# Decoder layer: second layernorm in the attention loop, transposes on TensorE, cross-attention tail on other banks, new order on every engine

**Profile.** The page is one execution under the profiler, slowest core; times in us unless marked ns, Lnnn a source line. Parts: engine busy times, 40 slices in busy tenths (PEclk is TensorE's granted clock), DMA queues, the critical chain, the costliest instruction groups (busy, mean ns, idle before and its releaser), DMA issues.

```text
span 2928.3 us, 48311 instructions
## 1 busy us (share of the span) xinstructions
PE 2532.3 (86%) x14288; PEld 1320.1 (45%) x14288; DVE 2095.2 (72%) x3905; ACT 1655.6 (57%) x4022; POOL 1431.8 (49%) x1067
## 2 busy tenths in 40 slices
PE   0899999999999986888888888888888888888884
PEld 0444444444444433444444444444444444444442
DVE  7767767767767764677677777677677677677674
ACT  3556656656656653556556556556556556556553
POOL 0576776776776761334344344344344344344342
PEclk9999999999999998999999999999999999999997
DMA  4355555555556544010010010010010010010010
GB/s 181 82 130 143 128 128 144 129 126 146 129 123 149 128 107 179 22 58 29 29 57 29 29 57 29 29 57 29 29 57 29 29 57 29 29 57 29 29 43 15
DMA packets 378344, 222.23 MB, mean 76 GB/s; under 512 B 342720, under 2 KB 344000, under 8 KB 378304
## 3 DMA queue, kind: packets, MB, share of 16 engines
q1 hardware_dynamic: 378304, 221.73, 27.3%
HBM read 104.24 MB, written 33.55 MB: 47 GB/s over the span
## 4 chain that ended last, share of the span: by engine, by line
PE 26%; DVE 18%; issue 11%; ACT 6%; DVEq 1%; POOL 0%; ACTq 0%; DMA 0%; POOLq 0%; SPq 0%
PE bq L1672 8%; PE bk L1589 7%; DVE qmax L1313 4%; DVE qsum L1328 3%; DVE qe L1321 3%; DVE amax L1350 2%; PE bu L1656 2%; PE ba L1656 2%; ACT kexp L1122 2%; DVE kneg L1338 2%; PE ba L1700 1%; PE bt L1610 1%; ACT gm L1178 1%; ACT code L1152 1%; DVE stats L1271 1%
## 5 line engine op out<-in xcount | busy, mean ns | idle before, releaser
L482 ACT ACTIVATE prob<-prob,negmax 128x128 f32<-128x128 f32 x1024 | 395.5, 388 | 48.1 <-DVE negmax L575 48.1
L1037 POOL TENSOR_TENSOR qe<-qe,qinv 128x512 f32<-128x512 f32 x256 | 265.4, 1042 | 295.1 <-DVE qinv L1332 295.1
L1338 DVE TENSOR_REDUCE kneg<-bk 128x1 f32<-128x1024 f32 x128 | 156.4, 1222 | 281.3 <-PE bk L1589 281.3
L431 POOL TENSOR_TENSOR prob_lo<-prob,prob_hi 128x1024 f16<-128x1024 f32 x128 | 272.6, 2130 | 115.2 <-ACT prob_hi L491 115.2
L423 POOL TENSOR_TENSOR prob<-prob,rsum 128x512 f32<-128x512 f32 x256 | 260.8, 1040 | 120.4 <-DVE rsum L585 117.0
L1134 ACT ACTIVATE qe<-qe,x_scale_q 128x512 f32<-128x512 f32 x256 | 181.1, 721 | 239.5 <-DVE qe L1321 239.3
L1589 PE MATMUL bk<-cx,x_wk 128*128 128x512 f32 x512 | 272.3, 658 | 44.8 <-ACT kexp L1122 44.8
L1122 ACT ACTIVATE kexp<-bk,kneg 128x1024 f32<-128x1024 f32 x128 | 144.3, 1127 | 264.8 <-DVE kneg L1338 264.8
L491 ACT CAST prob_hi<-prob 128x1024 f16<-128x1024 f32 x128 | 133.4, 1042 | 238.9 <-POOL prob L423 238.9
L1631 PE MATMUL ba<-kext,cxt 128*128 128x512 f32 x512 | 257.9, 595 | 1.1 <-ACT kext L1129 1.1
L734 PE MATMUL acc<-wqkv_hi,xnt_hi 128*128 128x512 f16 x512 | 197.4, 386 | 63.0 <-DMA xnt_lo<-xn_lo 63.0
(11 more groups left out here) (184 smaller groups left out, 6083.9 us busy)
## 6 DMA issues: line engine op xcount, KB each, us to landing
xa<-x SPq DMA_DIRECT2D x32, 512.0 KB, 4.3
xres<-x SPq DMA_DIRECT2D x32, 512.0 KB, 3.4
x_dram<-x SPq DMA_DIRECT2D x32, 512.0 KB, 3.0
x_x<-x_dram SPq DMA_DIRECT2D x32, 512.0 KB, 4.2
cx<-ctx SPq DMA_DIRECT2D x32, 512.0 KB, 5.0
x_res<-x_dram SPq DMA_DIRECT2D x32, 512.0 KB, 5.3
out<-y SPq DMA_DIRECT2D x32, 512.0 KB, 2.9
stage_qkv<-wqkv_t SPq DMA_DIRECT2D x8, 768.0 KB, 11.9
```

Of the source, the lines that this page charges most:

```text
L431: nc.gpsimd.tensor_tensor(prob_lo[:, pair, :].rearrange("q k t -> q (k t)"), prob[:, pair, :, :].rearrange("q k g t -> q (k g t)"), prob_h ...
L482: last = nc.scalar.activation(prob[:, k, g, :], prob[:, k, g, :], ACT.Exp, bias=negmax[:, k, g:g + 1], accum_out=psums[:, k, g:g + 1])
L1037: nc.gpsimd.tensor_tensor(e, e, qinv[:, r, :].unsqueeze(2).to_broadcast([P, XH, XD]), ALU.mult).then_inc(S["q_norm"], 1)
L1338: nc.vector.tensor_reduce(kneg[:, j:j + 1], bk[:, :, :], AX.XY, ALU.max, negate=True).then_inc(S["k_max"], 1)
```

**Starting point.**

| what | us |
|---|---|
| median of 3 runs | 2932.95 |
| the profiled execution's own time | 2930.22 |
| its span in the profile | 2928.3 |
| TensorE busy | 2532.3 (86%) |
| VectorE busy | 2095.2 (72%) |
| ScalarE busy | 1655.6 (57%) |
| GpSimd busy | 1431.8 (49%) |

**Computes.**

```python
# x, ctx: (32, 128, 1024) fp32
x = x + attn(layernorm(x))            # 32 heads, 8 kv heads, head size 32, rope, causal, 128 tokens
x = x + xattn(layernorm(x), ctx)      # linear attention over (1024 columns, 128 channels), 8 heads of 64
x = x + ffn(layernorm(x))             # int8-coded SwiGLU, 1024 -> 512 -> 1024

# attn
attn = softmax(where(causal, q @ k.T / sqrt(32), -max)); out = (attn @ v) @ Wo.T
# xattn: softmax of qh over the head's 64 channels, of kh over the 1024 columns
context = einsum('bhdn,bhen->bhde', kh, vh); out = einsum('bhde,bhdn->bhen', context, qh)
out = Wo @ out + bo; out = out / norm(out over 128 channels) * g * sqrt(128)
# ffn: codes = round(x * inv_smooth / scale), scale = row maximum / 127; gate and up; silu; codes again; down
```

**Patch.** The probabilities are no longer split: one fp32 tile is transposed on TensorE, in groups of four 128x128 blocks, through two of the score banks, and ScalarE copies each group out; attending is 8 fp32 matmuls in place of 24 fp16 ones. xn is transposed on TensorE too, and split behind the transposes (ScalarE the high half, VectorE the low one). The second layernorm is taken at the end of the attention loop, one pipeline step later, from the x1 in SBUF; its two fp16 halves go to DRAM and the second stage loads them. In the second stage the tail uses the two banks of the transposes (`tail = bt`), with the column sums of squares on one of them. The order of steps changes on every engine. Cut to its core:

```diff
@@ attention: GpSimd, ScalarE
-            def prob_low(c, p):
...
-                nc.gpsimd.tensor_tensor(prob_lo[:, pair, :].rearrange("q k t -> q (k t)"),
...
-            def prob_high(c, p):
...
+            def prob_out(c, k):
+                if counts(2 * c - 1 + k // NJ):
+                    act.wait_ge(s_av, 2 * c - 1 + k // NJ)
+                act.wait_ge(s_pt, 8 * c + k + 1)
+                nc.scalar.copy(probt[:, k, :], scores[:, 2 + k % 2, :]).then_inc(s_pte, 1)
+            def xnt_high(b, h):
...
+                nc.scalar.copy(xnt_hi[:, 4 * h:4 * h + 4, :].rearrange("p k t -> p (k t)"), acc[h][:, :]).then_inc(s_xhi, 1)
@@ attention: VectorE
+            def xnt_low(b, h):
...
+            def ln2_statistics(g):
+                dve.wait_ge(s_x1, 2 * g + 2)
+                for h in range(2):
+                    nc.vector.bn_stats(stats2[:, h, :], x1[:, h * BANK:(h + 1) * BANK]).then_inc(s_ord2, 1)
+            def ln2_rows(g):
...
+                nc.vector.tensor_scalar(xn2[:, :], x1[:, :], mom2[:, 0:1], rstd2[:, 0:1], ALU.subtract,
+                                        ALU.mult).then_inc(s_xn2, 1)
@@ attention: TensorE
+            def transpose_xn(b, h, front):
...
+                for k in range(4):
+                    at_k = (4 * h + k) * P
+                    last = nc.tensor.transpose(acc[h][:, k * P:(k + 1) * P], xn[:, at_k:at_k + P], id32[:, :])
+            def transpose_prob(c, k):
+                if k < 2:
+                    pe.wait_ge(s_masked, 8 * c + 8)
+                else:
+                    pe.wait_ge(s_pte, 8 * c + k - 1)
+                pe.wait_ge(s_norm, 8 * c + k + 1)
+                for g in range(NG):
+                    last = nc.tensor.transpose(scores[:, 2 + k % 2, g * P:(g + 1) * P], prob[:, k, g, :], id32[:, :])
+                last.then_inc(s_pt, 1)
             def attend(e, n):
...
-                for a, w in ((0, 0), (1, 0), (0, 1)):
-                    for j in range(NJ):
-                        k = NJ * n + j
-                        last = nc.tensor.matmul(acc[2 + n][DH * j:DH * j + DH, :], v[:, a, k * DH:(k + 1) * DH], probt[:, w, k, :],
-                                                start=(a == 0 and w == 0), stop=(w == 1))
+                for j in range(NJ):
+                    k = NJ * n + j
+                    last = nc.tensor.matmul(acc[2 + n][DH * j:DH * j + DH, :], v[:, k * DH:(k + 1) * DH], probt[:, k, :],
+                                            start=True, stop=True)
@@ attention: TensorE's order, behind score(c, 0)
+                if back: attend(e, 0)
+                project_q(i, 0); score(c, 1); attend(e, 1); project_q(i, 1)
+                transpose_prob(c, 0); transpose_prob(c, 1)
+                project_kv(i, soft)
+                transpose_prob(c, 2); transpose_prob(c, 3); transpose_rope(i, 0); transpose_rope(i, 1); transpose_prob(c, 4)
+                output_projection(e, 0, soft)
+                transpose_prob(c, 5); transpose_prob(c, 6); transpose_xn(i + 1, 0, front); transpose_xn(i + 1, 1, front)
+                transpose_rope(i, 2); transpose_prob(c, 7); output_projection(e, 1, soft)
@@ second stage
+        tail = bt
             def query_project(b, s):
                 if s == 0:
-                    pe.wait_ge(S["xn_low"], b + 1)
-                if s < 2:
-                    if counts(2 * b - 1 + s):
-                        pe.wait_ge(S["xt_ready"], 2 * b - 1 + s)
-                else:
-                    if counts(8 * b + s - 1):
-                        pe.wait_ge(S["q_taken"], 8 * b + s - 1)
+                    pe.wait_ge(S["xn_loaded"], 16 * (b + 1))
+                if counts(8 * b + s - 1):
+                    pe.wait_ge(S["q_taken"], 8 * b + s - 1)
             def query_transpose(b, s):
+                if s == 0:
+                    if counts(2 * b):
+                        pe.wait_ge(S["xt_ready"], 2 * b)
@@ second stage: TensorE's order, from heads(b) on
+  heads; context_transpose 0; key_project 0; query_transpose 4; context_transpose 1; code_transpose 0
+  query_transpose 5; attended 0; key_project 1; query_transpose 6; feed gate; query_transpose 7; code_transpose 1
+  key_project 2; feed up; attended 1; key_project 3; inter_transpose; squares; down 0, 1; row_norms 0, 1
```

More of the change, by code:

```diff
@@ L68, in phase_attention @@
 def phase_attention(nc, d, shared, x1_dram, batches):
+    xn2_dram = shared["xn2_dram"] = nc.dram_tensor("xn2_dram", (batches, P, 2 * E), FP16, kind="Internal").ap()
     ctx = ExitStack()
@@ L96, in phase_attention @@
         prob = sb("prob", [P, 8, NG, P])
-        prob_hi = sb("prob_hi", [P, 8, NG * P], FP16)
-        prob_lo = sb("prob_lo", [P, 8, NG * P], FP16)
-        probt = sb("probt", [P, 2, 8, NG * P], FP16)
+        probt = sb("probt", [P, 8, NG * P])
         stage_o = ([prob[:, 2 * k:2 * k + 2, :, :].rearrange("p a g t -> p (a g t)") for k in range(KC // 2)]
-                   + [probt[:, k // 2, 4 * (k % 2):4 * (k % 2) + 4, :].rearrange("p a t -> p (a t)").bitcast(FP32)
-                      for k in range(KC // 2)])
+                   + [probt[:, 2 * k:2 * k + 2, :].rearrange("p a t -> p (a t)") for k in range(KC // 2)])
         with ExitStack() as stage_ctx:
@@ L120, in phase_attention @@
             s_u = stage_ctx.enter_context(nc.semaphore("u_full"))
-            s_w = [[stage_ctx.enter_context(nc.semaphore(f"weights_loaded{n}_{k}")) for k in range(KC)] for n in range(2)]
+            s_w = [stage_ctx.enter_context(nc.semaphore(f"weights_loaded{k}")) for k in range(KC)]
+            s_wo_in = stage_ctx.enter_context(nc.semaphore("output_weights_loaded"))
             s_const = stage_ctx.enter_context(nc.semaphore("constants_loaded"))
@@ L310, in phase_attention @@
         s_exp = sem("exp_done")
-        s_rinv = sem("sums_inverted")
         s_rsum = sem("rsum_ready")
         s_norm = sem("prob_ready")
-        s_phi = sem("prob_high")
-        s_plo = sem("prob_low")
-        s_pt = [sem(f"probt_landed{p}") for p in range(4)]
+        s_pt = sem("probt_full")
+        s_pte = sem("probt_ready")
         s_av = sem("av_full")
@@ L321, in phase_attention @@
         s_x1 = sem("x1_ready")
+        s_ord2 = sem("ln2_order")
+        s_var2 = sem("variance2_ready")
+        s_rstd2 = sem("rstd2_ready")
+        s_ln2 = sem("rstd2_scaled")
+        s_xn2 = sem("xn2_ready")
+        s_x2hi = sem("xn2_high")
+        s_x2lo = sem("xn2_low")
+        s_x2st = sem("xn2_stored")
         block = ctx.enter_context(nc.Block())
         def walk(eng, run, weights=None):
-            run(-1, True, True, False, False, False)
+            run(-1, True, False, False, False, False)
             if weights:
                 weights()
[L329 to L332, removed]
+            run(0, True, True, False, False, False)
+            run(1, True, True, True, False, False)
+            run(2, True, True, True, True, False)
+            with eng.Fori(3, batches - 1) as i:
                 run(i, True, True, True, True, True)
[L334 to L337, removed]
+            run(batches - 1, False, True, True, True, True)
+            run(batches, False, False, True, True, True)
+            run(batches + 1, False, False, False, True, True)
+            run(batches + 2, False, False, False, False, True)
         @block.sync
@@ L380, in store, with run @@
                 sp.dma_start(x1_dram[bass.ds(e, 1), :, :].rearrange("o p e -> (o p) e"), x1[:, :]).then_inc(s_store, 16)
-            def run(i, more, ln, front, soft, back):
-                c, e = i - 1, i - 2
+            def run(i, ln, front, soft, back, post):
+                c, e, g = i - 1, i - 2, i - 3
+                if ln:
+                    load_x(i + 1)
                 if back:
                     load_residual(e)
[L386 to L395, removed]
+                if post:
+                    store_xn2(g)
                 if back:
                     store(e)
-            load_x(0)
             walk(sp, run)
             sp.wait_ge(s_store, 16 * batches)
+            sp.sem_inc(s_passed_sp, 1)
+            sp.wait_ge(s_x2st, 16 * batches)
             sp.sem_inc(s_passed_sp, 1)
@@ L437, in rstd_pow, with run @@
                 nc.gpsimd.tensor_tensor(rstd[:, :], moments[:, 1:2], minus_half[:, :], ALU.pow).then_inc(s_rstd, 1)
[L439 to L446, removed]
+            def run(i, ln, front, soft, back, post):
+                c, e, g = i - 1, i - 2, i - 3
                 if soft:
                     normalise(c, 0)
-                    normalise(c, 1)
                 if ln:
@@ L518, in k_out, with xn2_high, run @@
                 nc.scalar.copy(kt[:, :, :].rearrange("p n t -> p (n t)"), acc[3][:, 0:NN * P]).then_inc(s_qka, 1)
[L520 to L526, removed]
-                c, e = i - 1, i - 2
+            def xnt_high(b, h):
+                if counts(b):
+                    act.wait_ge(s_kv, b)
+                act.wait_ge(s_xnt, 2 * b + h + 1)
```

(137 more changed lines are left out.)

496 lines of the change are left out of this document (219 added, 277 removed).

**Effect.** Run time went down by 3.7%.

The kernel after takes 2825.41 us (median of 4 runs, 2824.28 to 2830.53) against 2933.95 us before (4 runs): a ratio of 0.9633, 95% interval 0.9617 to 0.965. It is faster by 108.5 us, where 36 us slower was forecast.

The account below looks back on a forecast made before the run. TensorE was taken to bound both stages, with about 250 us of waits in the second. Attention loop 138 us longer, second stage 102 us shorter: 2933 + 138 - 102 = 2969 us, range 2860 to 3040.

Parts of the forecast that it names:

- the gain of the second stage: Cross attention and feed-forward loop: 3.2 us of TensorE's 8 us of waits a batch saved, 102 us in all.
- TensorE's own work there: Second stage: TensorE's work was claimed unchanged; only waits would shrink.
- VectorE's layernorm time, partly on the path: Second stage: loses layernorm statistics, 1.3 us, and rows, 0.8 us of VectorE a batch, partly on the path.
- the query projections that no longer wait for the tail: Second stage: query projections stop waiting for the previous batch's tail; no separate size given.
- the new order, which "may save some" of the 60 us: Second stage: new order may save some of the 60 us in which transposes waited for ScalarE's copies.
- The named way to the other side: Second stage: freed query banks and new order end 200 of 250 us of waits, about 2870 us; faster: chance 0.35.
- one term of the wrong sign: Attention loop: attending, from 24 fp16 matmuls to 8 in fp32, estimated to give 0.5 us a batch back.
- Transposes on the engine that sets the loop's end: Attention loop: 32 transposes of probabilities and 8 of xn on TensorE add 4.6 to 5.8 us a batch.
- The forecast's own bounds: Attention loop: transposes cost 4.6 to 5.8 us a batch, from 0.114 to 0.146 us per fp32 128x128 transpose.
- That the DMA transposes and GpSimd's splitting had not set the loop's end: Attention loop: removing DMA transposes and most GpSimd splitting gains nothing, since TensorE set its end.

**Why the prediction was wrong.**

**The main cause of the outcome is the new order of steps in the second stage (cross attention and feed-forward).** With the second layernorm moved and the tail on the query banks in both, the old order took 54.45 us a batch and 3092.98 us in all, the new order 46.83 us and 2840.55 us. That is 252 us, against 156 us that the attention loop lost. (The new order here includes another bank for the column sums of the norms, which was not changed alone.) With neither the order nor the banks of after, moving the layernorm alone left the batch at 54.45 us, where it had been 54.46 us.

**The step that failed: the gain of the second stage, put at 3.2 us of TensorE's 8 us of waits a batch, 102 us in all.** It was 8.1 us a batch and 256 us in all. The total of the waits was read correctly from the profile: 7.7 us of idle time a batch. After, 1.8 us are left. The forecast took two fifths of them without working out which waits the new order ends: it named only those for ScalarE's copies of transposed keys (47.1 us in 22 batches, 1500 to 2700 us) and for the tail (6.0 us), and left out those for feed-forward codes (50.0 us), for key exponentials (26.2 us), for copies of transposed queries (25.0 us) and for the second codes (15.0 us). All of them went. In TensorE's old list these steps stand ahead of others that the new list takes first: the first code transposes, for one, now stand behind the heads, both context transposes and a key projection. That this is what ended the waits is shown for the copies of transposed keys and queries, whose waits return when the first half of TensorE's list alone is put back (36.2 and 21.5 us in 24 batches); for the others it is read from the lists.

**The forecast also put the change of TensorE's own work there at nothing, and its busy time fell by 2.2 us a batch, from 46.7 to 44.5 us for the same matmuls.** That is some 70 of the 256 us. Part of it is the clock: before, 9 of 23 batches are 1.5 us longer than the others and have a mean granted clock of 0.97, the others 1.00, which is 0.6 us a batch. In one of the longer ones, the key projection behind a wait of 0.96 us took 3.40 us, in place of 1.88 us, at a granted clock of 0.50. The rest comes with the waits: at a clock of 1.00 in both, TensorE is busy for 46.3 us a batch before and 44.5 us after, and with the first half of its list put back, also at 1.00, for 45.6 us. How a wait adds to the busy time was not measured; the profile models the ends of matmuls, and the end of one that no next matmul overlaps may count there.

**Which part was expected to give that gain.** The forecast named three: VectorE's layernorm time, partly on the path; the query projections that no longer wait for the tail; and the new order, which "may save some" of the 60 us of waits for ScalarE's copies. The first gives nothing by itself. The second gives 0.5 us (46.83 us with the tail back on the query banks, 46.32 us after), and in the old order the move of the tail and its sums made the batch 2.3 us longer, with two new waits: 1.2 us of the tail for the copies of transposed context, and 0.7 us of the key transposes for the tail. The third gives nearly all. The named way to the other side, 200 of 250 us of waits gone at 2870 us, is close to what happened to the waits: 5.9 us a batch, 189 us over 32 batches, went. But it put the freed banks beside the order, and it too left TensorE's busy time unchanged, so 2870 us was still 45 us too much.

**The order acts as one schedule across engines.** TensorE's first half of a batch put back alone costs 3.8 us (50.14 us). VectorE's list put back alone gives 59.19 us, 2.4 us worse than the old order everywhere on the same banks (56.78 us) and 4.7 us worse than the old order on the old banks (54.45 us). TensorE's new list has the up projection behind the third key projection, VectorE's old list has the third key maximum behind the chain that starts from the up projection, so each list waits for a step of the other: in one batch VectorE 4.31 us for the projection and TensorE 3.92 us for the exponential that follows the maximum. A theory that VectorE's list alone carried the gain of the first half (query sums delaying ScalarE, and this TensorE) fell. How much each engine's list contributes stays open; only the joint effect and TensorE's first half are measured.

**The attention loop: the right way, with one term of the wrong sign.** Transposes on the engine that sets the loop's end were expected to cost 4.6 to 5.8 us a batch; they are busy for 5.3 us and, by the starts of the matmuls around them, lengthen the batch by 4.4 us. Attending was expected to give 0.5 us back, and took 0.4 us more (busy for 2.1 us, 1.7 us before): its fp32 form is fewer matmuls and not less time. The batch grew by 4.74 us (31.48 to 36.22 us), forecast 4.3 us; the loop by 156 us, forecast 138 us. The forecast's own bounds less the 0.5 us give 4.1 to 5.3 us, with 4.7 us in the middle; it took 4.3 us without a reason. TensorE's idle time is 0.2 us a batch before and after, until the loop runs out. That the DMA transposes and GpSimd's splitting had not set the loop's end holds: GpSimd's busy time there fell from 563 to 328 us in 800 us, the loop's time rose.

**The layernorm matters only in the new order, and mostly by way of the clock.** With it back in the second stage and all else as after, the batch is 48.93 us, 2.6 us more, and the kernel 2908.39 us. GpSimd's subtraction, which makes the low half of the layernorm's rows, then runs into VectorE's gated product: the product takes 2.03 us, and 0.69 us without it. The Trainium skill, SBUF — State Buffer, section "Who interferes with whom", says that a VectorE instruction with two inputs in SBUF contends with a GpSimd instruction that reads SBUF, over ports that are an exclusive lock; the trace agrees: GpSimd's instruction starts 0.65 us before VectorE's and ends at 2215.99 + 2.13 = 2218.1 us, VectorE's 0.55 us later. The codes come late, TensorE waits 1.30 us, and in 24 of 25 batches its clock then drops from 2.4 to 1.2 GHz for 3 to 7 us; in the batch shown the second half of the down projection takes 1.91 us in place of 1.03 us. In the one batch with the same wait and the clock at its higher level throughout, the batch is 46.93 us long. So about 2.0 of the 2.6 us are the lower clock, and the layernorm itself, with its wait, costs some 0.6 us. The Trainium skill, TensorE: Matmul & The Clock Gate, section "HAM oscillation — how this bites in real kernels", describes a loop that pays for a return to the lower clock in every turn because of a wait in it; the trace agrees in all batches but that one, though the wait is shorter here than the 3 to 5 us of the loop described. What spared the one batch is not shown, and no other place for the subtraction was tried.

**What to carry to other kernels.**

When an engine that does the same work in every batch is idle for 14% of a stage in many small waits, list those waits and ask of each whether the new order ends it: here one order ended all six, and the engine's busy time fell with them. A change of order has to be judged on all engines at once, since one list put back alone can be worse than all of them put back (59.19 us a batch against 56.78 us). A transfer of work from one stage to another is priced in each stage by the engine that sets its end: here VectorE's layernorm put no wait on TensorE in the attention loop and, in the old order, was worth nothing to remove from the other. The wait that a freed bank ends is in the profile beforehand: 6.0 us in 22 batches, 0.3 us a batch, and the banks gave 0.5 us.

**What the runs showed of the hardware.**

With the layernorm back in the second stage, a wait of 1.30 us on TensorE, behind fp32 matmuls without a gap, was followed by a granted clock of 0.50 (1.2 GHz) for 3 to 7 us in 24 of 25 batches, and the second stage's mean fell to 0.96; in the batch shown the lower clock cost 2.7 us over the same steps, twice the wait that it followed. Such a wait does not always do it: one batch with the same 1.30 us stayed at 1.00. In the kernel before, the clock fell at a wait of 0.96 us, behind sixteen matmuls of one column, in the batch looked at, and 14 of 23 batches stayed at 1.00. Eight fp32 matmuls that each fill 32 of 128 output partitions, in place of 24 fp16 ones, cost more, not less: 2.1 us for 1.7 us a batch. VectorE's 128x512 smoothing took 2.50 us beside a GpSimd subtraction and 0.69 us without it, and in the old order the 1.8 us it lost did not show in the mean batch (54.46 and 54.45 us).
